# Experts' rows gated and added into the result in memory by indirect transfers, in place of a gathering stage

## What was changed

Each row sent to an expert becomes 528 numbers long: 512 of the token, its number, its four gates and its four experts. Unused rows of `xbuf` are filled from a constant that carries the numbers of spare rows behind the result. The result starts as T1, stored from the shared part on. For each expert VectorE picks the gate that belongs to this expert and the token numbers, multiplies Y by the gate as it leaves PSUM, and GpSimd issues three indirect transfers that add the rows to the result in memory. `whose` waits until the expert two before has been added. The store of Y, `out_e` and `combine` go.

```diff
+ROW = D + 16
+TOKEN, GATES, CHOSEN = D, D + 1, D + 1 + TOP
...
-                                     zeros[:].unsqueeze(1).to_broadcast([P, CLEAR // P, D])).then_inc(cleared, 16)
+                                     blank[:]).then_inc(cleared, 16)
...
-    (oT0, zLow, zHigh), (SG, SU, SD) = weights
+    (oT0, _, _, packed), (SG, SU, SD, _) = weights
     T1 = sb("t1", [P, TILES, D])
-    Z = [half[:, k, :] for half in (zLow[:].rearrange("p c (a n) -> p (c a) n", n=D), zHigh[:]) for k in range(TILES // 2)]
+    packed = packed[:, 0:TILES * ROW].rearrange("p (k n) -> p k n", n=ROW)
+    Z = [packed[:, k, 0:D] for k in range(TILES)]
...
+        for q in range(QUARTERS - 1):
+            sp.wait_ge(acc_ready, (q + 1) * T)
+            sp.dma_start(out[q * QUARTER:(q + 1) * QUARTER, :].rearrange("(k p) d -> p k d", p=P),
+                         T1[:, q * T:(q + 1) * T, :]).then_inc(out_begun, 16)
+        sp.dma_start(out[N:N + 2 * P, :].rearrange("(k p) d -> p k d", p=P), T1[:, 0:2, :]).then_inc(out_begun, 16)
+        sp.dma_start(out[N + 2 * P:N + CAP, :], T1[0:CAP - 2 * P, 2, :]).then_inc(out_begun, 16)
...
-                                            Z[i // TOP], None, bounds_check=EXPERTS * STRIDE - 1,
+                                            packed[:, i // TOP, :], None, bounds_check=EXPERTS * STRIDE - 1,
...
+        chain(dve.tensor_copy(packed[:, :, GATES:GATES + TOP], by_tile(gates)))
+        chain(dve.tensor_copy(packed[:, :, CHOSEN:CHOSEN + TOP], by_tile(eidx)))
+        chain(dve.tensor_copy(packed[:, :, TOKEN], token[:]))
+        chain(dve.memset(packed[:, :, CHOSEN + TOP:], 0.0))
...
+    own = [sb(f"own{p}", [P, BLOCKS, TOP]) for p in range(2)]
+    gate_of = [sb(f"gate{p}", [P, BLOCKS]) for p in range(2)]
+    token_of = [sb(f"token{p}", [P, BLOCKS], U32) for p in range(2)]
+    current = sb("current", [P, 1])
+    meta_step, y_whole = sem("meta_step"), sem("y_whole")
+    begun, adding, y_added = sem("begun"), sem("adding"), sem("y_added")
...
+                sp.wait_ge(meta_step, META * (e - 1) - 2)
...
-        def store(e, p):
-            at = e * STRIDE
-            sp.wait_ge(y_ready, BLOCKS * e + BLOCKS + 1)
-            sp.dma_start(scr["out_e"][bass.ds(at, BIG), :], Y[p][0:BIG, 2, :]).then_inc(y_stored[p], 16)
-            sp.dma_start(scr["out_e"][bass.ds(at + BIG, 2 * P), :].rearrange("(k p) d -> p k d", p=P),
-                         Y[p][:, 0:2, :]).then_inc(y_stored[p], 16)
...
+        last = BANK // P
+        sp.wait_ge(*shared["acc_ready"])
+        sp.dma_start(out[N - last * P:N, :].rearrange("(k p) d -> p k d", p=P), shared["T1"][:, TILES - last:, :]
+                     ).then_inc(shared["out_begun"][0], 16)
         with sp.Fori(0, PAIRS - 1) as it:
             for p in range(2):
                 load(it * 2 + 2 + p, p, False)
-                store(it * 2 + p, p)
         sp.wait_ge(x_full, FILLS * (EXPERTS - 1))
+        sp.wait_ge(meta_step, META * (EXPERTS - 1) - 2)
         rows_in(EXPERTS - 1, 0)
-        for p in range(2):
-            store(EXPERTS - 2 + p, p)
+        sp.wait_ge(y_added, EXPERTS + 2)
+
+    @block.gpsimd
+    def _(pool):
+        def expert(e, it, p, c):
+
+            for b in range(BLOCKS):
+                k, r = (b - 1) % BLOCKS, NONE if b >= c else P if b else BIG
+                pool.wait_ge(y_ready, BLOCKS * e + (b + 1 if b < fills(c) - 1 else BLOCKS) + 1)
+                pool.sem_inc(begun, 1)
+                pool.indirect_dma_start(out, bass.IndirectOffsetOnAxis(token_of[p][0:r, k:k + 1], 0), Y[p][0:r, k, :], None,
+                                        bounds_check=N + CAP - 1, compute_op=ALU.add).then_inc(adding, 16)
+            pool.wait_ge(adding, 16 * BLOCKS * (e + 1))
+            pool.sem_inc(y_added, 1)
+
+        pool.wait_ge(shared["rows_ready"], 1)
+        pool.wait_ge(*shared["out_begun"])
+        pool.sem_inc(begun, 1)
+        with pool.Fori(0, PAIRS) as it:
+            sizes = [count(pool, it * 2 + i) for i in range(2)]
+            for p in range(2):
+                branches(pool, sizes[p], lambda c: expert(it * 2 + p, it, p, c))
...
+        def whose(e, it, p):
+
+            dve.wait_ge(x_in[p], 32 * it + 32)
+            dve.wait_ge(y_added, e + 1)
+            dve.scalar_tensor_tensor(own[p][:], X[p][:, :, CHOSEN:CHOSEN + TOP], current[:, 0:1], X[p][:, :, GATES:GATES + TOP],
+                                     ALU.is_equal, ALU.mult).then_inc(meta_step, 1)
+            dve.tensor_copy(token_of[p][:], X[p][:, :, TOKEN]).then_inc(meta_step, 1)
+            dve.wait_ge(meta_step, META * e + 2)
+            dve.tensor_scalar(current[:], current[:], 1.0, None, ALU.add).then_inc(meta_step, 1)
+            dve.tensor_reduce(gate_of[p][:], own[p][:], AX.X, ALU.add).then_inc(meta_step, 1)
...
-                dve.wait_ge(y_stored[p], 32 * it + 32)
                 dve.wait_ge(half_out, e + 1)
-                dve.tensor_tensor(Y[p][0:BIG, 2, :], fold[:], psD[0:BIG, :], ALU.add).then_inc(y_ready, more(0, fills(c), BLOCKS))
-
-            def out(b):
+                dve.tensor_tensor(Y[p][0:BIG, 2, :], fold[:], psD[0:BIG, :], ALU.add).then_inc(y_whole, 1)
+                dve.wait_ge(y_whole, e + 1)
+                dve.wait_ge(meta_step, META * e + META)
+                dve.tensor_scalar(Y[p][0:BIG, 2, :], Y[p][0:BIG, 2, :], gate_of[p][0:BIG, 2:3], None, ALU.mult
+                                  ).then_inc(y_ready, more(0, fills(c), BLOCKS))
+
+            def large_out(b):
                 dve.wait_ge(d_full, BLOCKS * e + (b + 1 if b < fills(c) - 1 else BLOCKS))
-                dve.tensor_copy(Y[p][:, b - 1, :], psD[:]).then_inc(y_ready, more(b, fills(c), BLOCKS))
+                dve.tensor_scalar(Y[p][:, b - 1, :], psD[:], gate_of[p][:, b - 1:b], None, ALU.mult
+                                  ).then_inc(y_ready, more(b, fills(c), BLOCKS))
...
+                whose(it * 2 + p, it, p)
...
-def combine(nc, ctx, block, scr, weights, slot, weight, shared, y_stored, out):
-
-    AHEAD = 6
...
-        "xbuf": dram("xbuf", [EXPERTS * STRIDE, D]), "out_e": dram("out_e", [EXPERTS * STRIDE, D]),
+        "xbuf": dram("xbuf", [EXPERTS * STRIDE, ROW]),
...
+    blank = np.zeros((EXPERTS * STRIDE // 16, ROW), np.float32)
+    blank[:, TOKEN] = N + np.arange(len(blank)) % STRIDE
     return {
+        "blank": blank, "token": np.arange(N, dtype=np.float32).reshape(TILES, P).T.copy(),
...
-    out = nc.dram_tensor("out", [N, D], F32, kind="ExternalOutput").ap()
+    out = nc.dram_tensor("out", [N + CAP, D], F32, kind="ExternalOutput").ap()
...
```

More of the change, by code:

```diff
@@ L960, in whole_attention @@
         weighed, sums, out = ([sb(f"{n}{i}", [P, BANK]) for i in range(2)] for n in ("weighed", "sums", "out"))
-        zeros = sb("zeros", [P, D])
+        blank = sb("blank", [P, CLEAR // P, ROW])
         psS, psM = ([ctx.enter_context(nc.psum_tensor(f"d_ps{n}{i}", [P, BANK], F32)) for i in range(RING)] for n in "SM")
@@ L973, in whole_attention @@
         stored, cleared, carried = [sem(f"stored{i}") for i in range(2)], sem("cleared"), sem("carried")
+        blank_in = sem("blank_in")
         def rows(p, a):
@@ L978, in rows @@
             return slice(at, at + HD)
-        CONSTS = GROUPS_Q + 4
+        CONSTS = GROUPS_Q + 3
         PER_STEP = 2 * F
@@ L1010, in _ @@
                     load(p, p)
+                sp.dma_start(blank[:], t["blank"].rearrange("(r p) d -> p r d", p=P)).then_inc(blank_in, 16)
+                sp.wait_ge(blank_in, 16)
                 def body(it, more):
@@ L1206, in _ @@
                 dve.memset(sums[1][:], 1.0).then_inc(consts_set, 1)
-                dve.memset(zeros[:], 0.0).then_inc(consts_set, 1)
                 dve.wait_ge(consts_set, CONSTS)
@@ L1656, in _, with route @@
                 body(CHUNKS - 1, False)
-def route(nc, ctx, block, t, scr, weights, slot, weight, row_tiles):
+def route(nc, ctx, block, t, scr, weights, row_tiles, out):
     QUARTER = BANK
@@ L1698, in route @@
     iota, bias = sb("iota", [P, EXPERTS]), sb("bias", [P, EXPERTS])
+    token = sb("token", [P, TILES])
     hot = oT0[:, 0:2, :].rearrange("p a (b e) -> p (a b) e", e=EXPERTS)
@@ L1707, in route @@
     total = sb("total", [P, TILES])
-    clamped, target = sb("clamped", [P, CHOICES]), sb("target", [P, CHOICES])
+    target = sb("target", [P, CHOICES])
     total_e = sb("total_e", [P, len(LARGER), EXPERTS])
@@ L1727, in route @@
     d_full, d_taken, acc_ready = sem("d_full"), sem("d_taken"), sem("acc_ready")
-    scattered = sem("scattered")
+    scattered, out_begun = sem("scattered"), sem("out_begun")
     LN = 2 * T + 1
     CONSTS = ((ident[:], t["ident"]), (cent[0:GROUPS, :], t["group_centroids"]), (cent[GROUPS:NC, :], t["expert_centroids"]),
-              (tri[:], t["before"]), (iota[:], t["iota"]), (bias[:], t["bias"].unsqueeze(0).to_broadcast([P, EXPERTS])))
+              (tri[:], t["before"]), (iota[:], t["iota"]), (bias[:], t["bias"].unsqueeze(0).to_broadcast([P, EXPERTS])),
```

(48 more changed lines are left out.)

## The computation

```python
shared = silu(xf @ sg) * (xf @ su) @ sd
...
masked = expert_scores * group_mask + (1.0 - group_mask) * -1000000000.0
top_scores, top_idx = jax.lax.top_k(masked, K)       # K = 4 of E = 32
# gates: softmax of the 4 scores
# for each expert e, for the first 320 tokens that chose it:
#     out_e[row] = (silu(x_row @ wg[e]) * (x_row @ wu[e])) @ wd[e]
# result[token] = x[token] + shared[token] + sum of gate * out_e[row of token]
```

## Where the time went without the edit

| | |
|---|---|
| time, median of 3 runs | 3858.38 us (3853.59 to 3866.16) |
| time of the profiled execution | 3864.92 us |
| its span | 3863.0 us |
| TensorE (PE) busy | 3442.9 us, 89% |
| VectorE (DVE) busy | 1159.0 us, 30% |
| ScalarE (ACT) busy | 955.7 us, 25% |
| GpSimd (POOL) busy | 402.5 us, 10% |

### Profiler output for the unedited kernel

How to read it: one execution, slowest core, us unless ns; L and a number is a source line. 1 busy time by engine, 2 the same in 40 slices (tenths; PEclk the granted TensorE clock), 3 DMA queues, 4 the chain that set the end, 5 groups by cost and what they waited for, 6 DMA issues and landing times. The chain is left out here.

```text
span 3863.0 us, 48720 instructions
## 1 busy us (share of the span) xinstructions
PE 3442.9 (89%) x17344; PEld 1580.4 (41%) x17345; DVE 1159.0 (30%) x2148; ACT 955.7 (25%) x1970; POOL 402.5 (10%) x417
## 2 busy tenths in 40 slices
PE   6893889799999998999999799999999989989990
PEld 2552777544444443222222254443344434333440
DVE  4544566403030303666666230000000000000004
ACT  2321555411110100555555211111111111111110
POOL 1100111111020101000000013430000000000007
PEclk8997889899999997999999889999999999999995
DMA  4328877321010102021211501115745384666527
GB/s 138 119 85 217 177 165 168 125 87 42 29 71 0 49 11 66 26 76 50 75 50 58 198 0 46 41 61 206 264 174 205 123 315 147 247 255 260 193 92 217
DMA packets 235123, 476.17 MB, mean 123 GB/s; under 512 B 63399, under 2 KB 64087, under 8 KB 234940
## 3 DMA queue, kind: packets, MB, share of 16 engines
q1 hardware_dynamic: 221660, 443.66, 35.2%
q0 software_dynamic: 10240, 26.67, 2.2%
q10 hardware_dynamic: 3040, 3.44, 0.3%
HBM read 364.90 MB, written 118.73 MB: 125 GB/s over the span
## 5 line engine op out<-in xcount | busy, mean ns | idle before, releaser
L1217 DVE TENSOR_REDUCE d_raw<-d_psM 128x1 f32<-128x512 f32 x512 | 329.4, 684 | 209.6 <-PE d_psM L1046 209.4
L1163 ACT ACTIVATE d_p<-d_psS 128x512 f32<-128x512 f32 x512 | 277.9, 594 | 240.7 <-PE d_psS L1070 239.7
L1046 PE MATMUL d_psM<-d_k,d_q 32*128 32x512 f32 x1024 | 314.8, 681 | 12.2 <-DMA d_v<-v 12.2
L2332 DVE TENSOR_TENSOR e_zT<-e_zT,e_psU 128x512 f32<-128x512 f32 x92 | 63.3, 688 | 731.6 <-PE e_psU L2170 439.3
L1082 PE MATMUL d_psO<-d_p,d_v 128*32 128x512 f32 x1024 | 271.6, 609 | 7.9 <-ACT d_sums L1155 4.2
L1082 PE MATMUL d_psO<-d_p,d_ones 128*32 128x512 f32 x1024 | 271.6, 609 | 0.0
L1070 PE MATMUL d_psS<-d_q,d_k 32*128 32x512 f32 x1024 | 271.6, 602 | 0.0
L1607 PE MATMUL c_psM<-c_xnT,c_w 128*128 128x512 f32 x512 | 223.2, 598 | 3.7 <-ACT c_xnT L1457 3.7
L1616 PE MATMUL c_psA<-c_w,c_hT 128*128 128x512 f32 x512 | 220.4, 592 | 0.0
L2170 PE MATMUL e_psG<-wg,e_zT 128*128 128x512 f32 x480 | 219.3, 599 | 0.0
L2219 PE MATMUL e_psA<-wd,e_hT 128*128 128x512 f32 x480 | 217.4, 595 | 0.0
(11 more groups left out here) (254 smaller groups left out, 5312.2 us busy)
## 6 DMA issues: line engine op xcount, KB each, us to landing
wg<-L_ffn_wg SPq DMA_DIRECT2D x32, 2048.0 KB, 9.4
wu<-L_ffn_wu SPq DMA_DIRECT2D x32, 2048.0 KB, 11.6
wd<-L_ffn_wd SPq DMA_DIRECT2D x32, 2048.0 KB, 10.9
xbuf<-d_zeros SPq DMA_DIRECT2D x16, 1280.0 KB, 6.8
e_zT<-xbuf SPq DMA_DIRECT2D x33, 512.0 KB, 10.3
out_e<-e_hT SPq DMA_DIRECT2D x32, 512.0 KB, 10.2
b_kA<-k SPq DMA_DIRECT2D x64, 220.5 KB
k<-a_pieces SPq DMA_DIRECT2D x8, 1323.0 KB, 4.8
```

The costliest lines, as they stand in the source:

```text
L1046: pe.matmul(psM[bank(p, n)][:], Q[p // 2][r, c * P:(c + 1) * P], K[p // 2][r, h * BANK:(h + 1) * BANK], start=True, stop=True, tile_positi ...
L1163: act.activation(probs[a][i % 2][:], psS[bank(p, n)][:], ACT.Exp).then_inc(exp_done, 1)
L1217: dve.tensor_reduce(raw[:, g, a, c, h:h + 1], psM[bank(p, n)][:], AX.X, ALU.max).then_inc(max_taken, 1)
```

## Timing with the edit

The edit saved 2.3% of the run time.

| | before | after |
|---|---|---|
| time, median of 4 runs each | 3859.59 us (3853.59 to 3866.16) | 3773.77 us (3772.52 to 3775.87) |
| ratio, 95% interval | | 0.9774 (0.9757 to 0.9791) |
| span of the profiled execution | 3863.0 us | 3772.5 us |
| GpSimd busy | 402.5 us | 472.1 us |

The account below looks back on a forecast made before the run. TensorE was taken to bound the experts' stage and GpSimd's 64 serial gathers the stage behind it; 3858.4 less 91 us for the removed stage and 1 us for shorter row waits gives 3766 us, range 3748 to 3788.

Parts of the forecast that it names:

- The gain is the removed stage: Behind the last expert: the GpSimd-bound stage of 64 gathers goes, ending at about 3772 us in place of 3863, 91 less.
- VectorE has time for the gates: Beside the experts: four small VectorE instructions and one 0.7 us pass per expert fit, since VectorE's products wait for TensorE.
- The strongest way to slower: Experts' stage: additions landing over an expert late hold VectorE, 4 us lost per expert, about 3894 us; slower 0.04.
- The end behind the last sum: After the last expert's sum: 0.7 us VectorE pass, 3.8 for three transfers, 5 for landing, ending at about 3772 us.
- 0.7 us for the gating pass: Behind the last expert's sum: one more VectorE pass over the 64 rows, about 0.7 us, as the sum itself.
- 3.8 for three issues: GpSimd's last indirect transfers: 0.98 us each as for scatters, with 0.30 us between two, three make 3.8 us.
- 5 for the landing: Last transfers' landing: 5 us allowed against 2.5 for scatters, because each row is read, added and written.
- The transfers' share hardly changes: Experts' stage: stores of 640 KB per expert go and the adds come, leaving the transfers' share about the same.
- 1 us for the experts' stage: Missing stores may give back a few of TensorE's 13.2 us waiting for experts' rows; 1 us counted.

## Looking back

### Why the prediction was right, and which terms it had wrong

The prediction said 3766 us (3748 to 3788) in place of 3858 us, because the gathering behind the last expert is taken away and the additions run beside TensorE. Measured were 3773.77 us in place of 3859.59, 85.8 us less.

- **The gain is the removed stage: right, and the main cause.** From the start of the last expert's last sum to the end it was 100.9 us before and is 16.9 us, 84.0 us less. It is won by overlap and not by cheaper transfers: GpSimd's busy time rose from 402.5 to 472.1 us, and with all 96 additions issued behind the last expert the kernel took 4063.78 us, 204 us more than before the change.
- **VectorE has time for the gates: right.** TensorE waited 13.4 us in all for VectorE's products before the change, and 13.4 us after it.
- **The strongest way to slower, additions that land a whole expert late: not so.** They land 5.4 us after issue (median, at most 9.3), and even behind the shortest experts 14.9 us pass until the next one reaches the same point. At the start of the experts VectorE waits 28.4 us in all, and 28.7 us with the additions left out.
- **The end behind the last sum, 0.7 us for the gating pass, 3.8 for three issues and 5 for the landing, 9.5 us in all: mis-sized.** From the end of that sum (3756.28 us) to the end of the span it is 16.2 us. The gating pass ends at 3756.95 (0.7 us, as counted), the first issue starts 0.9 us later (not counted), the three issues take 4.7 us and not 3.8, the landing some 1.3 us beyond the last issue, and the remaining 8.7 us are GpSimd's drain of 7.9 us and the closing of the block. (The 3.8 held three gaps of 0.30 us where three issues have two, but only 0.98 us for an issue that takes 1.32 to 1.43.) The prediction knew nothing of the drain; its 5 us for the landing were too many and covered part of it, by luck. With GpSimd's last wait given to SyncE the drain ended 7.9 us behind the last issue in place of 9.8, so it does not shrink when it starts earlier.
- **"The transfers' share hardly changes", so 1 us for the experts' stage: the mean came true, the reasoning failed.** Averaged from 2630 us to the end of the last expert's work (3763 us before, 3772 after), the transfers' share is 55.5% before and 57.8% after, and by the medians the experts' stage gained 85.8 - 84.0 = 1.8 us (5.7 in the two profiles). (The stage is counted from the half sum of the first expert to that of the last.) But this small sum hides two large terms, which the prediction did not weigh; that they nearly cancel is luck. Both arise behind experts of class 1, those with at most 64 rows, where TensorE is done before the next expert's rows are there; from 3123 to 3182 us the transfer engines were 98.1% busy before and 90.4% after. The 640 KB stored per expert, always all 320 rows however few are used, cost 21.2 us in the stage when they were put back beside the additions (1126.5 us against 1105.3, in the slowest of four executions; the times differ by 17.0 in the median). Before the change the stage was 19.0 us longer than in the kernel with neither stores nor additions (1111.0 against 1092.0; VectorE's work differs too). The additions, which move only the used blocks, cost 13.3 us (1105.3 against 1092.0 with the additions left out; 11.5 against 1093.8 with all of them behind the last expert; about 9 by the times). With SyncE waiting for the output as it had for the store, but no bytes moved, the stage took 1103.0 us, and with a store of 64 rows 1106.0; so it is the large part of the store that costs, not the order of the queue.
- **How the additions cost TensorE time.** Its wait for rows is 10.7 us in all with them and 3.3 without, 7.4 of the 13.3 us. Most of the rest lies behind the two longest of these waits: after standing for 4.0 us TensorE worked at a granted clock of 0.50 (1.2 of 2.4 GHz) from 3466.8 to 3468.4 us, and 16 products took 6.04 us in place of 3.65; after 3.9 us at 3158 us the clock was 0.57 on the mean of 3159 to 3163 us, and 16 products took 5.35 us. Without the additions the clock was 1.00 in both places.
- **The difference of 7.8 us between 3766 and 3773.77.** The prediction had counted 92 us, 91 behind the last sum and 1 in the stage. The change gained 85.8: 7 us less behind the last sum, 0.8 more in the stage, if the 84.0 us of the two profiles hold for the medians. The other 1.6 us are the median of before, which rose from 3858.38 to 3859.59 us with a fourth run, and rounding. The gain of the stage is smaller than what differs from run to run: four kernels with all additions beside the experts and at most 64 rows stored took 1103.0 to 1108.0 us for the stage, and the time before spread from 3853.59 to 3866.16 us. What the stage gains in the mean of many profiles is open.

In "DMA: Bandwidth & Descriptors", section "SWDGE vs HWDGE vs iDMA", the Trainium skill says that transfers issued by GpSimd and by SyncE go through different queues inside each transfer engine, and that the engine takes turns between them. The trace agrees as far as it goes: the additions stand in queue 0 and the loads in queue 1, and with a full queue 1 they still land in 5.5 us (median of ten from 3123 to 3182 us), against 2.7 us at the end of the program, while a load of 2 MB takes 16.3 to 19.1 us there. So the small additions get through beside the loads; what they cost shows in TensorE's wait for rows, 10.7 us with them and 3.3 without.

In "Perfetto Trace Analysis", section "DMA Instruction — SWDGE (GPSIMD)", the Trainium skill says that such an instruction ends in the profile when its descriptors are written, not when the data has moved. The last addition agrees: its instruction takes 1.32 us, its landing 2.6 us from issue.

### What to carry to other kernels

A serial stage at the end can be worth moving beside the bottleneck engine even if the moved work becomes longer: what counts is whether each piece ends before the buffer that it holds is needed again (here at most 9.3 us, where the shortest expert takes 14.9). Its price is then to be looked for where the queues are full, here behind the short experts, where TensorE stands until the next rows are there; a share of transfers averaged over the stage, 55.5% before and 57.8% after, does not show it. Behind the last piece, count also what the issuing engine does to close the program.

### What the runs showed of the hardware

- **GpSimd's closing drain.** It took 7.906 us in the changed kernel (3764.4 us to 3772.3) and exactly that in the kernels with the stores put back, with the store's wait alone, with a store of 64 rows and with all additions at the end. With GpSimd's last wait given to SyncE it ended 7.9 us behind the last issue. Without any additions it took 5.29 us. In the kernel before it lay hidden behind the last gathers: it ran from 3838.7 to 3860.1 us and ended 5.3 us after GpSimd's last issue. Why it is 7.9 us in some kernels and 5.3 in others is open. For comparison, SyncE's drain took 7 ns, VectorE's 24 ns, ScalarE's 0.5 us and that on TensorE's queue 3.3 us.
- **An indirect addition costs more to issue than an indirect scatter** (1.43 against 0.98 us), and hardly less for two rows than for a whole block: the last two transfers, of two rows each, took 1.36 and 1.32 us.
- **Additions are dear in the transfer engines.** From 2630 us on, queue 0 moved 12.21 MB in 7.2% of the engines' time, queue 1 211.52 MB in 50.6%: by the bytes that the profile counts, 0.59% per MB against 0.24%, about 2.5 times. Against the gathers of before, which move rows of the same length, it is about 1.9 times: 6.7 us of all 16 engines per MB (7.2% of 1142 us) against 3.5 (63.1% of the 93 us from 3767 to 3860 for 16.78 MB).
- **A wait can cost TensorE more than its length.** Behind a wait of 4.0 us the granted clock was 0.50 at first, and 16 products took 6.04 us; behind one of 2.4 us it was 1.00, and they took 3.65 us.
